# Row squares of one token group moved from TensorE Gram products to VectorE and ScalarE passes, in a post-LayerNorm block on one core

## The edit

The four Gram products and their reads go. Instead, in the second sweep, VectorE adds the high and low parts of group 0, two feature blocks at a time, into `first_whole`; ScalarE squares that in place one part later; VectorE adds the squares into `first_square_sum`; TensorE takes the column sums behind part 14. To make room for the new tiles the spill buffers are two instead of eight. Three decode steps go from the first sweep to the second, and the turns of blocks 2 to 6 stand one part later. The variance of group 0 is formed at the end of the second sweep.

```diff
-    STATS_AHEAD = 2
-    GRAM_TILES = PER_GROUP
-    SQUARE_BANK = {1: 5, 2: 6, 3: 7}
+    SLOTS = 2
+    SQUARE_BANK = (4, 5, 6, 7)
+    FIRST_WHOLE_AT = (2, 5, 8, 11)
+    FIRST_SQUARES_BEHIND = 14
...
-    FIRST_STEPS = [2, 2, 2, 1, 1, 2, 1, 2, 1, 2, 2, 2, 2, 2, 2, 2]
-    SECOND_STEPS = [3, 2, 2, 3, 2, 2, 2, 3, 2, 2, 2, 3, 2, 2, 2, 3]
+    FIRST_STEPS = [2, 2, 2, 1, 1, 1, 1, 1, 2, 2, 2, 2, 2, 2, 1, 1]
+    SECOND_STEPS = [3, 3, 2, 3, 2, 2, 3, 2, 2, 3, 2, 3, 2, 3, 2, 3]
...
-    TURN_IN_FIRST = {6: 2, 12: 3}
-    TURN_IN_SECOND = {1: 4, 6: 5, 11: 6}
+    TURN_IN_FIRST = {7: 2, 13: 3}
+    TURN_IN_SECOND = {2: 4, 7: 5, 12: 6}
...
-        parts = at("parts", 160.25, [8, WIDE], f32)
+        parts = at("parts", 160.25, [SLOTS, WIDE], f32)
+        first_whole = at("first_whole", 162.3125, [2, GROUP], f32)
+        first_square_sum = at("first_square_sum", 166.3125, [GROUP], f32)
...
# TensorE, turn(b)
                 elif b == KB - 1:
-                    pe.wait_ge(squares_read, GRAM_TILES)
+                    pe.wait_ge(var1, 2)
...
-            def tile_squares(j):
-                g, c = divmod(j, PER_GROUP)
-                cut = slice(c * P, (c + 1) * P)
-                pe.wait_ge(z_lo_made, PAIRS * (g + 1))
-                if j >= 2:
-                    pe.wait_ge(squares_read, j - 1)
-                else:
-                    pe.wait_ge(gelu_done, KB * (GROUPS - 1) + UNIT_BANKS.index(GRAM_BANKS[j]) + 1)
-                squares(GRAM_BANKS[j % 2], lambda k: zz[:, 1, g, k, cut], lambda k: zz[:, :, g, k, cut]).then_inc(gram_done, 1)
...
             def group_squares(g):
-                pe.wait_ge(squares_added, PAIRS * g)
+                if g == 0:
+                    pe.wait_ge(gelu_done, KB * GROUPS)
+                    pe.wait_ge(first_added, 2 * PAIRS - 1)
+                    total = first_square_sum
+                else:
+                    pe.wait_ge(squares_added, PAIRS * g)
+                    total = square_sum
                 for c in range(PER_GROUP):
-                    last = nc.tensor.matmul(acc[:, SQUARE_BANK[g], c:c + 1], square_sum[:, c * P:(c + 1) * P], one_col,
+                    last = nc.tensor.matmul(acc[:, SQUARE_BANK[g], c:c + 1], total[:, c * P:(c + 1) * P], one_col,
                                             start=True, stop=True)
                 last.then_inc(gram_done, 1)
 
-            for j in range(STATS_AHEAD):
-                tile_squares(j)
             for j in range(TILES):
-                if STATS_AHEAD <= j + 1 < GRAM_TILES:
-                    tile_squares(j + 1)
                 early_part(0, j)
...
                 early_part(1, j)
                 if j in TURN_IN_SECOND:
                     turn(TURN_IN_SECOND[j])
+                if j == FIRST_SQUARES_BEHIND:
+                    group_squares(0)
...
# ScalarE, save(q, j)
-                if m >= 8:
-                    act.wait_ge(spilled[m % 8], 16 * (m // 8))
-                    if m < TILES + 8:
-                        act.wait_ge(mean1, m - 7)
+                if m >= SLOTS:
+                    act.wait_ge(spilled[m % SLOTS], 16 * (m // SLOTS))
+                    if m < TILES + SLOTS:
+                        act.wait_ge(mean1, m - SLOTS + 1)
...
             def square_whole(g, r):
-                n = PAIRS * (g - 1) + r
-                act.wait_ge(whole_made, n + 1)
-                part = whole[WHOLE_IN[r]][:, :, :]
+                act.wait_ge(whole_made, PAIRS * g + r + 1)
+                part = whole[WHOLE_IN[r]][:, :, :] if g else first_whole[:, :, :]
                 nc.scalar.activation(part, part, ACT.Square).then_inc(squared1, 1)
...
                 done = decode_steps(SECOND_STEPS[j], done)
+                if j - 1 in FIRST_WHOLE_AT:
+                    square_whole(0, FIRST_WHOLE_AT.index(j - 1))
                 save(1, j)
...
# VectorE
-            def tile_squares(j):
-                dve.wait_ge(gram_done, j + 1)
-                read_squares(GRAM_BANKS[j % 2], zsq[:, j:j + 1], squares_read)
+            def make_first_whole(r):
+                if r:
+                    dve.wait_ge(first_added, 2 * r - 1)
+                pair = slice(2 * r, 2 * r + 2)
+                nc.vector.tensor_tensor(first_whole[:, :, :], zz[:, 0, 0, pair, :].bitcast(f32),
+                                        zz[:, 1, 0, pair, :].bitcast(f32), ALU.add).then_inc(whole_made, 1)
+
+            def add_first_squares(r):
+                dve.wait_ge(squared1, r + 1)
+                total = first_square_sum[:, :]
+                if r == 0:
+                    nc.vector.tensor_tensor(total, first_whole[:, 0, :], first_whole[:, 1, :], ALU.add).then_inc(
+                        first_added, 1)
+                else:
+                    for n in range(2):
+                        dve.wait_ge(first_added, 2 * r - 1 + n)
+                        nc.vector.tensor_tensor(total, total, first_whole[:, n, :], ALU.add).then_inc(first_added, 1)
 
             def make_whole(g, r):
                 if (g, r) == (1, 0):
-                    for slot in range(4):
-                        dve.wait_ge(spilled[slot], 16 * (EARLY_PARTS // 8))
+                    dve.wait_ge(first_added, 2 * PAIRS - 1)
+                    for part_spilled in spilled:
+                        dve.wait_ge(part_spilled, 16 * (EARLY_PARTS // SLOTS))
                 if (g, r) == (1, 2):
-                    for slot in range(4, 8):
-                        dve.wait_ge(spilled[slot], 16 * (EARLY_PARTS // 8))
+                    dve.wait_ge(gram_done, 1)
...
-            for j in range(STATS_AHEAD):
-                tile_squares(j)
             for j in range(TILES):
-                if STATS_AHEAD <= j + 1 < GRAM_TILES:
-                    tile_squares(j + 1)
                 for g, r in FIRST_Z[j]:
                     make_z_lo(g, r)
                 done = decode_steps(FIRST_STEPS[j], done)
             for j in range(TILES):
                 done = decode_steps(SECOND_STEPS[j], done)
+                if j in FIRST_WHOLE_AT:
+                    make_first_whole(FIRST_WHOLE_AT.index(j))
+                if j - 2 in FIRST_WHOLE_AT:
+                    add_first_squares(FIRST_WHOLE_AT.index(j - 2))
+            square_means()
+            group_variance(0)
             sum_step(1, 0)
...
-            square_means()
-            group_variance(0)
```

More of the change, by code:

```diff
@@ L226, in post_ln_block @@
         z_hi_made, z_lo_made = sem("z_hi_made"), sem("z_lo_made")
-        spilled = [sem(f"spilled{s}") for s in range(8)]
+        spilled = [sem(f"spilled{s}") for s in range(SLOTS)]
         reloaded = [sem(f"reloaded{s}") for s in range(4)]
@@ L230, in post_ln_block @@
         ones_made, g_ones_made = sem("ones_made"), sem("g_ones_made")
-        gram_done, squares_read = sem("gram_done"), sem("squares_read")
+        gram_done, first_added = sem("gram_done"), sem("first_added")
         mean1, var1, rstd1 = sem("mean1"), sem("var1"), sem("rstd1")
@@ L337, in spill @@
                 sp.wait_ge(saved, m + 1)
-                sp.dma_start(out[j * P:(j + 1) * P, q * QUARTER:(q + 1) * QUARTER], parts[:, m % 8, 0:QUARTER]).then_inc(
-                    spilled[m % 8], 16)
+                sp.dma_start(out[j * P:(j + 1) * P, q * QUARTER:(q + 1) * QUARTER], parts[:, m % SLOTS, 0:QUARTER]).then_inc(
+                    spilled[m % SLOTS], 16)
             def reload(j):
@@ L346, in reload @@
                     sp.wait_ge(stored[j % 4], 16 * (j // 4))
-                sp.wait_ge(spilled[j % 8], 16 * (2 + j // 8 + 1))
+                sp.wait_ge(spilled[j % SLOTS], 16 * ((TILES + j) // SLOTS + 1))
                 sp.dma_start(rows[:, j % 4, 0:HALF], out[j * P:(j + 1) * P, 0:HALF]).then_inc(reloaded[j % 4], 16)
@@ L840, in save @@
                 act.wait_ge(part_done, m + 1)
-                if m >= 8:
-                    act.wait_ge(spilled[m % 8], 16 * (m // 8))
-                    if m < TILES + 8:
-                        act.wait_ge(mean1, m - 7)
+                if m >= SLOTS:
+                    act.wait_ge(spilled[m % SLOTS], 16 * (m // SLOTS))
+                    if m < TILES + SLOTS:
+                        act.wait_ge(mean1, m - SLOTS + 1)
                 width = QUARTER if q else WIDE
-                nc.scalar.activation(parts[:, m % 8, 0:width], acc[:, j % 4, q * QUARTER:q * QUARTER + width],
+                nc.scalar.activation(parts[:, m % SLOTS, 0:width], acc[:, j % 4, q * QUARTER:q * QUARTER + width],
                                      ACT.Copy).then_inc(saved, 1)
@@ L1184, in group_variance @@
                 c = slice(PER_GROUP * g, PER_GROUP * (g + 1))
[L1185 to L1190, removed]
+                dve.wait_ge(gram_done, g + 1)
+                total = acc[:, SQUARE_BANK[g], 0:PER_GROUP]
                 dve.wait_ge(var1, 2 * g + 1)
@@ L1238, in add_squares @@
             def add_squares(g, r):
-                dve.wait_ge(squared1, PAIRS * (g - 1) + r + 1)
```

(5 more changed lines are left out.)

## What the kernel has to compute

```python
# x: (4, 512, 1024) float32, 2048 tokens of 1024 features
attn = einsum('ds,td->st', w1, w2) * sparse_mask
y = einsum('bds,st->bdt', x, attn) + b2
x = layernorm(x + gelu(y))
# any-precision linear layer; LUT-decoded weights
e = norm(x, axis=-1); mask = e > 64.0
w_l = dequant_kbit(qweight, lut4, 4)     # 4 bitplanes
w_h = dequant_kbit(qweight, lut8, 8)     # 8 bitplanes
y = where(mask[..., None], x @ w_h.T, x @ w_l.T) + bias
x = layernorm(x + y)
```

## The kernel as it stood

| what | value |
|---|---|
| median of 3 runs | 297.0 us (296.19 to 297.24) |
| profiled execution, its own time | 297.11 us |
| its span | 295.1 us |
| granted TensorE clock, mean | 0.996 |
| PE busy | 280.9 us (95%) |
| PE weight loads busy | 245.2 us (83%) |
| DVE busy | 222.3 us (75%) |
| ACT busy | 196.1 us (66%) |
| POOL busy | 57.0 us (19%) |
| chain of waits: PE | 69% |

### Its profile

One profiled execution on the slowest core, in us unless ns is written; L12 is line 12 of the kernel. 1 busy time (PEld: TensorE's weight loads), 2 busy tenths in 40 slices (PEclk: granted clock), 3 DMA queues, 4 the chain that ended last, 5 costly groups with the idle time before them and its releaser, 6 DMA issues.

```text
span 295.1 us, 4871 instructions
## 1 busy us (share of the span) xinstructions
PE 280.9 (95%) x1835; PEld 245.2 (83%) x1835; DVE 222.3 (75%) x380; ACT 196.1 (66%) x257; POOL 57.0 (19%) x83
## 2 busy tenths in 40 slices
PE   6999999899999999999999999999999999999990
PEld 2788866667668999999999999999988887887780
DVE  1679999897868977997979686297589778656272
ACT  2866368988999879989989996472457484113110
POOL 4000001533354211221200000001141124262101
PEclk9999999999999999999999999999999999999998
DMA  6999999999999711111111111165088754333423
GB/s 207 400 359 359 376 376 340 242 244 244 207 201 195 147 39 36 56 36 51 40 39 53 38 53 38 51 141 221 16 289 273 244 196 178 113 139 117 171 92 132
DMA packets 28480, 49.78 MB, mean 169 GB/s; under 512 B 2464, under 2 KB 11936, under 8 KB 28448
## 3 DMA queue, kind: packets, MB, share of 16 engines
q1 hardware_dynamic: 23392, 40.53, 39.9%
q0 software_dynamic: 4352, 8.39, 15.8%
q10 hardware_dynamic: 704, 0.46, 0.5%
HBM read 36.79 MB, written 12.58 MB: 167 GB/s over the span
## 4 chain that ended last, share of the span: by engine, by line
PE 69%; ACT 7%; SPq 7%; DVE 7%; issue 5%; DMA 3%; POOLq 0%; POOL 0%; DVEq 0%; ACTq 0%
PE acc L577 17%; PE acc L579 17%; PE acc L578 17%; PE acc L506 4%; DMA w<-in_w2d 3%; PE acc L481 2%; SPq L286 2%; ACT leaf L753 2%; ACT zz L796 2%; PE acc L516 2%; PE acc L482 2%; PE acc L483 2%; DVE leaf L1045 1%; PE acc L560 1%; DVE zz L1087 1%
## 5 line engine op out<-in xcount | busy, mean ns | idle before, releaser
L577 PE MATMUL acc<-lin,zz 128*128 128x256 f32 (+2 forms) x424 | 130.7, 308 | 0.3 <-issue 0.3
L579 PE MATMUL acc<-lin,zz 128*128 128x256 f32 (+2 forms) x424 | 129.9, 306 | 0.0
L578 PE MATMUL acc<-lin,zz 128*128 128x256 f32 (+2 forms) x424 | 129.5, 305 | 0.0
L577 PEld LDWEIGHTS acc<-lin,zz 128*128 128x128 f32 x424 | 80.1, 189 | 4.5 <-issue 0.5
L579 PEld LDWEIGHTS acc<-lin,zz 128*128 128x128 f32 x424 | 80.0, 189 | 4.1
L578 PEld LDWEIGHTS acc<-lin,zz 128*128 128x128 f32 x424 | 80.2, 189 | 3.9
L753 ACT ACTIVATE leaf<-planes,lut,flip 128x1024 f32<-128x1024 uint8 x56 | 67.5, 1237 | 1.3 <-DVE dest L1045 1.3
L1045 DVE COPY_PREDICATED leaf<-planes,leaf 128x1024 f32<-128x1024 uint8 x32 | 43.6, 1364 | 13.9 <-ACT leaf L753 13.2
L864 ACT ACTIVATE junk<-rows,cols 128x1024 bf16<-128x1024 f32 x15 | 17.2, 1147 | 34.1 <-DVE cols L1171 34.1
L1045 DVE COPY_PREDICATED dest<-planes,leaf 128x1024 f32<-128x1024 uint8 x24 | 32.5, 1356 | 3.7 <-ACT leaf L753 2.3
L1533 POOL DMA_DIRECT2D z<-in_xr x16 | 19.4, 1218 | 70.9 <-ACT z L735 69.5
(11 more groups left out here) (115 smaller groups left out, 408.4 us busy)
## 6 DMA issues: line engine op xcount, KB each, us to landing
z<-in_xt SPq DMA_DIRECT2D x16, 512.0 KB, 8.7
z<-in_xr POOLq DMA_DIRECT2D x16, 512.0 KB, 8.5
out_rows<-rows SPq DMA_DIRECT2D x15, 512.0 KB, 3.4
out_rows<-parts SPq DMA_DIRECT2D x32, 128.0 KB, 1.7
rows<-out_rows SPq DMA_DIRECT2D x16, 256.0 KB, 2.8
w<-in_w1d SPq DMA_DIRECT2D x7, 512.0 KB, 9.0
off_band<-in_mask_rest SPq DMA_DIRECT2D x8, 448.0 KB, 4.8
w<-in_w2d SPq DMA_DIRECT2D x3, 584.0 KB, 9.0
```

The source lines that it names most:

```text
L577: nc.tensor.matmul(bank, hi, w_hi, start=k == 0, stop=False)
L578: nc.tensor.matmul(bank, hi, w_lo, start=False, stop=False)
L579: last = nc.tensor.matmul(bank, lo, w_hi, start=False, stop=k == KB - 1)
```

## On the chip

Slower: a run takes 1.3% more time than it did.

The changed kernel took 301.0 us (median of 4 runs, 299.26 to 301.72) against 296.6 us for the kernel before (295.98 to 297.24): ratio 1.0127, 95% interval 1.0102 to 1.0152. It is slower, which the forecast had held likeliest, but by 4.4 us and not by about 1, and outside the range of 295.5 to 300.3. The profiled execution took 301.72 us with a span of 299.7 us. Two executions of the kernel before, taken beside the experiments further down, ran at a mean granted clock of 0.56 and 0.75 and took 461.0 and 350.4 us; they are left out everywhere.

A forecast was written before the change was run, and what follows sets the result against it. The prediction took TensorE to bound the two sweeps the change touches. Products gone (-1.9 us), column sums (+0.95) and new waits (+2) gave about +1 us: 298.0 us, range 295.5 to 300.3.

The forecast's parts named there:

- Only two of the four Gram products lie on the path: First sweep: the first two fill a wait for weights before part 0; only the third and fourth count, -1.9 us.
- What that idle time costs: Ahead of part 0, first sweep: TensorE idles where two products stood, waiting for weights until 93.6 us; no cost was added.
- The decode slips, and TensorE waits for it: Second sweep: added VectorE and ScalarE work delays decoding; 1 to 4 us of new TensorE waits, most likely 2.
- The column sums: Behind part 14, second sweep: four sums add 0.95 us; their inputs come near 191.5 us, due near 190.
- What the wait costs: Second sweep: new TensorE waits entered the sum by their own length, most likely 2 us.
- The sum: Whole kernel: -1.9 for products gone, +0.95 for column sums, +2 for waits, about +1 us.
- The strongest way to the other side: Decode keeps its place within the turns' slack: 296.0 us, or 295.3 with an earlier tail; no separate chance given.
- Two spill buffers instead of eight: Little cost to ScalarE: it may be up to three parts late, and a spill lands in 1.7 us.

## Afterwards

### Why the direction was right and the size was not

**Main cause.** The change takes TensorE work out where TensorE had to wait anyhow, and puts passes on VectorE and ScalarE, whose decode chain then comes too late for TensorE; and in the profiled execution each of the two holes that this leaves on TensorE, 2.65 and 2.4 us, is followed by some 3.4 us at half clock. With the new passes cut to eight columns, the kernel took 0.9955 of the time of the kernel before, against 1.0127 with them in full: 1.7%, 5.1 us. With the passes in full, but two unread Gram products put back into the first hole and the turn of block 6 moved behind part 14 (and the column sums behind part 15), it took 1.0008, level with the kernel before.

**Only two of the four Gram products lie on the path: right.** Part 0 of the first sweep waits for the low half of block 1's weights. From the turn of block 1 to part 0 it was 3.81 us with the two products between them, and 3.80 us without.

**What that idle time costs: the step that failed.** The forecast took the stretch that the products leave empty as free, and put no term for the clock behind an idle TensorE into its sum. TensorE idled 2.65 us, and then the granted clock was 0.50, with 0.215 us from matmul to matmul instead of 0.12 us, so that part 0 took 4.48 us instead of 2.95: +1.5 us. Two unread products put back into the gap removed this: 1.0081 of the kernel before instead of 1.0127, 1.4 us. The products had been free, and had kept the clock up as well. The Trainium skill, in "TensorE: Matmul & The Clock Gate", Part 1 (The HAM clock gate), says that "the default state is throttled, and activity releases the throttle" and gives 1.2 GHz and 2.4 GHz as the two levels; the trace agrees, with 0.50 and 1.00.

**The decode slips, and TensorE waits for it: right.** VectorE's busy time in the second sweep went from 33.6 to 43.4 us and ScalarE's from 37.8 to 45.2. ScalarE was foretold near 46; VectorE's 46.5 us of 47 was too full a picture, as it had 43.4 of 54, and the chain came late with neither engine full. Before, the identity of block 6 was ready at 177.8 us and its turn began at 180.5, 2.7 us of slack. After the change, the identity was foretold for 184 us and was ready at 185.9; the turn, now one part later and due at 183.5, waited 2.4 us, where 1 to 4 us of waits with 2 as the likeliest had been counted. With the two unread products put back, and so without the first half clock, it waited 2.45 us too, so the wait does not come from that. TensorE had no other wait in the second sweep. The column sums, foretold as late by a microsecond or two, did not wait, as the late turn had held TensorE back long enough for them: their squares were ready at 193.8 us and they began at 194.2. With the turn moved back by two parts, the column sums behind part 15 did wait, 1.2 us.

**What the wait costs: mis-sized, by the clock again.** The forecast counted a wait by its own length, and that came out right, but the 2.4 us wait brought another 1.5 us, since part 13 behind it ran at half clock (4.46 us for 2.95). With the turn late enough not to wait, the half clock was gone as well, and the kernel took 1.0030 of the time before instead of 1.0127: 2.9 us less, though 1.2 us of wait had come back at the column sums. The one trace of that kernel also lacks the half clock behind the first hole, so a part of the 2.9 us may be that.

**The sum.** The forecast had -1.9 + 0.95 + 2 = about +1 us. The terms that it had came out at -1.9 + 0.9 + 2.2 = +1.2 us; the term that it lacked, two parts at half clock, is +3.0 us. That is 4.2 us, of 4.4 measured.

**The strongest way to the other side** was a decode that keeps its place within the slack of the turns, 1.0 us faster than before, at 296.0 us. It did not keep it. The kernel with passes of eight columns, whose decode does, shows that price to have been about right: 295.6 us, 0.45% or 1.3 us faster than the kernel before.

**Two spill buffers instead of eight: right, no cost on the path.** VectorE waited 3.9 us for the last spill at the end of the second sweep, but from the last save of that sweep to the end of the span it was 102.0 us before and 101.6 us after. ScalarE waited for no spill in the two sweeps.

What stays open: in which executions the clock drops behind a hole of 2.6 us. It did in the profiles of the changed kernel and of the narrow passes, and did not in that of the later turn, with the same hole. Open too is whether VectorE's passes or ScalarE's do more to make the chain late.

### What to carry to other kernels

Before taking work off the bottleneck engine, look at what that work stands in front of: if the next instruction waits for something else, the work is free, and on TensorE it may even be worth having for the clock. Price a wait on TensorE not only by its own length but by the matmuls behind it at half clock; here 2.4 us of wait cost about 4 (2.4 and 1.5 at half clock). When work moves to engines that run a chain beside it, a busy share does not say whether there is room: in the second sweep VectorE went from 70% to 80% and ScalarE from 79% to 84%, and the chain still came 2.4 us late. Count how much each step of the chain slips up to its consumer (the turn), against the slack there (2.7 us here), and move the consumer by what is missing.

### What the runs showed of the hardware that was not expected

TensorE holes of 2.4 to 2.65 us were enough for the granted clock to fall from 1.00 to 0.50, in four cases of five: both holes of the changed kernel (2.65 and 2.43 us), the one left with the two products put back (2.45 us), and the first with the narrow passes (2.64 us). The fifth, 2.64 us in the profile of the later turn, was followed by no drop. The fall did not come at a fixed distance: by half-microsecond windows it was seen 0.1 to 1.1 us behind the restart of TensorE, and full clock was back some 3.4 us after the fall (94.9 to 98.3 us at the first hole). Holes of 1.2 us, one in each of three profiles, were not followed by it.

The kernel with narrow passes took 294.5 to 298.1 us from one execution to the next, the slower ones with the lower mean granted clock. One drop costs 1.5 us, so a single one does not span this range; only one of these executions has a trace, and the mean clock also counts the end of the kernel, where the clock falls with no TensorE work left.
